# Context projection of a Perceiver layer in two row halves of TensorE, with a shallower key pipeline

### What is the reference?

```python
def rmsnorm(x, gamma):
    norm = jnp.sqrt(jnp.sum(x * x, axis=-1, keepdims=True)) * x.shape[-1] ** (-0.5)
    return x / jnp.maximum(norm, RMS_EPS) * gamma
# x: context (1, 4096, 192); latents: (1, 256, 256); 4 heads of 64
xn = layernorm(x, ln_x_g, ln_x_b)
ln = layernorm(latents, ln_l_g, ln_l_b)
q = ln @ Wq.T
kv = jnp.concatenate([xn @ Wkv.T, ln @ Wlkv.T], axis=1)     # 4096 + 256 rows, 512 channels
k, v = (kv[..., :INNER], kv[..., INNER:])                   # INNER = 256
q, k, v = (split_heads(q), split_heads(k), split_heads(v))
qn = rmsnorm(q, qn_g) * SCALE
kn = rmsnorm(k, kn_g)
attn = jnp.einsum('bhid,bhjd->bhij', qn, kn)
attn = jnp.where(full_mask[:, None, None, :], attn, -jnp.finfo(attn.dtype).max)
attn = jax.nn.softmax(attn, axis=-1)
out = jnp.einsum('bhij,bhjd->bhid', attn, v)                # then @ Wo.T + bo
```

### Which lines change?

The 192 channels are cut into three slices of 64 rows (`CK`, `NCK`) in place of two of 96. Transposed context and weights are held twice over the partitions: partitions 0 to 63 hold what the key half needs, 64 to 127 what the value half needs (the context the same in both). `in_lanes` gives the key product to the upper 64 rows of TensorE and the value product to the lower 64, alternating. The weight loads and the gains go first on the sync queue, now in ten transfers in place of two. The transposed context has a semaphore and two transfers of its own, and the natural one no longer waits for TensorE.

The steps of the pipeline move closer: squares, norm and scale of group g are in step g, the turn of g-2 and the first scores and maxima of g-4. The last groups are drained in another order, with other counts of matmuls that keep the clock, and only one late copy on VectorE. The latent group's first scores are taken from `keyB`. `q_split` uses fewer, wider operations.

```diff
-        ctxt = v(take(2 * 2 * PAIR, parts=CT), "p (s k n) -> p s k n", s=2, k=2)
-        wc = two(take(2 * 512, parts=CT))
+        ctxt = v(take(2 * NCK * PAIR), "p (s k n) -> p s k n", s=2, k=NCK)
+        wc = v(take(NCK * C), "p (k n) -> p k n", k=NCK)
...
+        lane = (slice(0, CK), slice(CK, P))
...
+                load_turned(g, s)
+
+            def load_turned(g, s):
+                for half in lane:
+                    sp.dma_start(ctxt[half, s], cT[bass.ds(g, 1)].rearrange("g p k n -> p (g k) n")
+                                 ).then_inc(sem(f"turned_in{s}"), 16)
...
-            sp.dma_start(wc_raw, v(wkvT, "(k p) n -> p k n", k=2)).then_inc(sem("wc_in"), 16)
-            sp.dma_start(colc, cols_ctx).then_inc(sem("wc_in"), 16)
+            for l, half in enumerate(lane):
+                sp.dma_start(wc_raw[half], v(wkvT, "(k p) n -> p k n", k=NCK)[:, :, l * C:(l + 1) * C]
+                             ).then_inc(sem("wc_in"), 16)
+            for half in lane:
+                at = half.start
+                sp.dma_start(colc[half, 0], cols_ctx[0:CK, 0:3]).then_inc(sem("wc_in"), 16)
+                sp.dma_start(colc[at:at + 32, 1], cols_ctx[CK:, 0:3]).then_inc(sem("wc_in"), 16)
+                sp.dma_start(colc[at + 32:at + CK, 1], cols_ctx[0:32, 1:4]).then_inc(sem("wc_in"), 16)
+                sp.dma_start(colc[half, 2], cols_ctx[32:, 1:4]).then_inc(sem("wc_in"), 16)
...
             def pool_step(g, s):
                 if not isinstance(g, int) or 1 <= g < NPAIR + 1:
                     value_low(g - 1, 1 - s)
-                if not isinstance(g, int) or 2 <= g < NPAIR + 2:
-                    low(g - 2, s)
-                if not isinstance(g, int) or 1 <= g < NPAIR + 1:
-                    scale_keys(g - 1, 1 - s)
+                    low(g - 1, 1 - s)
+                scale_keys(g, s)
...
                     values(g, s)
-                if has(g - 2, NPAIR):
-                    high(g - 2, s)
+                    square(g, s)
+                if has(g - 1, NPAIR):
+                    high(g - 1, 1 - s)
                 if has(g, NPAIR):
-                    square(g, s)
+                    value_high(g, s)
                 if has(g + 1, NCP):
                     deviation(g + 1, 1 - s)
-                if has(g - 1, NPAIR):
-                    key_norm(g - 1, 1 - s)
-                if has(g - 4, NPAIR):
-                    store_keys(g - 4, s)
-                if has(g, NPAIR):
-                    value_high(g, s)
+                key_norm(g, s)
+                if has(g - 2, NPAIR):
+                    store_keys(g - 2, s)
...
-                if has(g - 1, NPAIR):
-                    sum_squares(g - 1, 1 - s)
+                sum_squares(g, s)
                 if has(g + 1, NCP):
                     ctx_aggr(g + 1, 1 - s)
-                if has(g - 1, NPAIR):
-                    key_scale(g - 1, 1 - s)
+                if isinstance(g, int) and g == 5:
+                    group_max(0, 0, 6, 0)
+                if has(g - 4, NPAIR) and not (isinstance(g, int) and g == 4):
+                    group_max(g - 4, g - 4, 6, s)
                 if has(g + 1, NCP):
                     ctx_rstd(g + 1, 1 - s)
-                if has(g - 6, NPAIR):
-                    group_max(g - 6, g - 6, 6, s)
+                key_scale(g, s)
...
+            def in_lanes(dst, stationary, moving):
+
+                for k in range(NCK):
+                    for l, half in enumerate(lane):
+                        ins = pe.matmul(dst[l], stationary[half, k], moving[half, k], start=k == 0, stop=k == NCK - 1)
+                return ins
...
                 for t in range(2):
-                    mine = [src[:, k, t * P:(t + 1) * P] for k in range(2)]
-                    product(bank[s][:, t * C:(t + 1) * C], mine, [w[:, k, 0:C] for k in range(2)])
-                    ins = product(bank[2 + s][:, t * C:(t + 1) * C], mine, [w[:, k, C:2 * C] for k in range(2)])
+                    ins = in_lanes((bank[s][:, t * C:(t + 1) * C], bank[2 + s][:, t * C:(t + 1) * C]),
+                                   ctxt[:, s, :, t * P:(t + 1) * P], wc)
                 ins.then_inc(sem("kv_mm"), 1)
...
-                if has(g - 3, NPAIR):
-                    turn_keys(g - 3, 1 - s)
-                if has(g - 6, NPAIR):
-                    first_scores(g - 6, s)
+                if has(g - 2, NPAIR):
+                    turn_keys(g - 2, s)
+                if isinstance(g, int) and g == 5:
+                    first_scores(0, 0)
+                if has(g - 4, NPAIR) and not (isinstance(g, int) and g == 4):
+                    first_scores(g - 4, s)
...
-            keys_values(last, 0)
+            latent_keys_values(last, 0)
             pe.wait_ge(sem("kraw"), NCP)
-            for g in range(last - 3, last + 1):
-                keep_clock({last - 2: 11, last - 1: 18}.get(g, 0), bank[1])
-                turn_keys(g, g % 2)
-                first_scores(g - 3, (g - 3) % 2)
-            for g in range(last - 2, last + 1):
-                keep_clock(3, bank[1])
-                first_scores(g, g % 2)
+            turn_keys(last - 2, 0)
+            first_scores(last - 4, 0)
+            keep_clock(16, bank[1])
+            turn_keys(last - 1, 1)
+            first_scores(last - 3, 1)
+            keep_clock(4, bank[1])
+            first_scores(last - 2, 0)
+            turn_keys(last, 0)
+            first_scores(last - 1, 1)
+            keep_clock(6, bank[1])
+            latent_scores(last, 0)
```

More of the change, by code:

```diff
@@ L23 @@
 CT = DC // 2
+CK = 64
+NCK = DC // CK
 HEADS = 4
@@ L137, in perceiver_layer @@
         lrw_sb = sb("lrw_sb", [P, 2])
-        small = sb("small", [P, 140])
+        small = sb("small", [P, 184])
         rt = sb("rt", [P, 232])
@@ L204, in perceiver_layer @@
         take, _ = region(wi_res[:].rearrange("p e k n -> p (e k n)"))
-        wc_raw = two(take(2 * 512, parts=CT))
+        wc_raw = v(take(NCK * C), "p (k n) -> p k n", k=NCK)
         lat = two(take(H2 * C))
@@ L212, in perceiver_layer @@
         gqk = take(DH)
-        cmean = take(CT, parts=CT)
-        bfree = two(take(2 * P, parts=CT))
+        cmean = take(P)
+        bfree = v(take(NCK * P), "p (k n) -> p k n", k=NCK)
         take, pos = region(S)
@@ L260, in perceiver_layer @@
         ys_lo = v(take(NP * C, F16), "p (s c) -> p s c", s=NP)
-        colc = small[0:CT, 0:4]
+        colc = v(small[:, 172:172 + 3 * NCK], "p (k o) -> p k o", k=NCK)
         c_st = v(small[:, 8:32], "p (s t n) -> p s t n", s=2, t=2)
@@ L268, in perceiver_layer @@
         ss = two(small[:, 48:64])
-        ksd = two(small[:, 64:80])
+        ksd = v(small[:, 140:172], "p (s n o) -> p s n o", s=2, o=2)
         krm = small[:, 80:88]
@@ L339, in perceiver_layer @@
         cn = v(ctx[0], "(g t p) c -> g p t c", t=2, p=P)
-        cT = v(ctxT, "(k p) (g n) -> g p k n", k=2, g=NCP)
+        cT = v(ctxT, "(k p) (g n) -> g p k n", k=NCK, g=NCP)
+        lane = (slice(0, CK), slice(CK, P))
         @block.sync
@@ L346, in load_ctx @@
                              ).then_inc(sem(f"ctx_in{s}"), 16)
-                sp.dma_start(ctxt[:, s], cT[bass.ds(g, 1)].rearrange("g p k n -> p (g k) n")
-                             ).then_inc(sem(f"ctx_in{s}"), 16)
+                load_turned(g, s)
[3 more added lines that the diff above has]
+                                 ).then_inc(sem(f"turned_in{s}"), 16)
             def reload(g, s):
                 sp.wait_ge(sem("ctx_stats"), g + 1)
+                sp.dma_start(ctxn[:, s], cn[bass.ds(g + 2, 1)].rearrange("g p t c -> p (g t) c")
+                             ).then_inc(sem(f"ctx_in{s}"), 16)
                 sp.wait_ge(sem("kv_mm"), g + 1)
-                load_ctx(g + 2, s)
+                load_turned(g + 2, s)
             def copy_high(g):
@@ L370, in _ @@
                 reload(g, g % 2)
+                if g == 0:
+                    sp.wait_ge(sem("rows_clear"), 1)
+                    sp.dma_start(keyA[DH:DH + 1], key_ones).then_inc(sem("keyA_in"), 16)
+                    sp.wait_ge(sem("mask16_done"), 1)
+                    for h in range(HEADS):
+                        sp.dma_start(keyA[DH + 1:KR, h, :], mask16).then_inc(sem("mrow_in"), 16)
+                if g == 3:
+                    copy_high(0)
             with sp.Fori(2, NCP // 2 - 1) as it:
@@ L373, in _ @@
                     reload(2 * it + s, s)
-                    copy_high(2 * it + s - 4)
-            for g in range(NCP - 6, NPAIR - LATE):
+                    copy_high(2 * it + s - 3)
+            for g in range(NCP - 5, NCP - 1):
                 copy_high(g)
+            sp.wait_ge(sem("keyB_done"), 16 * NPAIR)
+            sp.dma_start(keyA[0:DH, :, NCTX:], keyB[0:DH, :, NCTX:]).then_inc(sem("latent_high"), 16)
             sp.wait_ge(sem("ctx_stats"), NCP)
-            sp.wait_ge(sem("kv_mm"), NPAIR)
+            sp.wait_ge(sem("kv_mm"), NPAIR + 1)
```

(124 more changed lines are left out.)

8 lines of the change are left out of this document (1 added, 7 removed).

### Where does the old version spend its time?

The page is one execution under the profiler, slowest core; times in us unless marked ns, Lnnn a source line. Parts: engine busy times, 40 slices in busy tenths (PEclk is TensorE's granted clock), DMA queues, the critical chain, the costliest instruction groups (busy, mean ns, idle before and its releaser), DMA issues.

```text
span 292.8 us, 6051 instructions
## 1 busy us (share of the span) xinstructions
PE 259.9 (89%) x2150; PEld 198.9 (68%) x2150; DVE 177.1 (60%) x490; ACT 159.6 (54%) x311; POOL 141.8 (48%) x138
## 2 busy tenths in 40 slices
PE   0989699999999789999999979899678899999985
PEld 0578677778877568898997767678456554555652
DVE  2647776777768978889894336487464728322102
ACT  1253777887888859999999980211000313333311
POOL 2866676877878628788887870280021400000000
PEclk9999799999999899999999999999999689999999
DMA  6933215335322980045180717990000001276601
GB/s 199 334 123 112 62 55 143 99 118 143 96 67 56 348 334 3 3 126 180 36 273 3 248 58 230 395 392 8 2 1 0 2 0 45 101 251 221 227 21 36
DMA packets 30369, 37.72 MB, mean 129 GB/s; under 512 B 2244, under 2 KB 26436, under 8 KB 30212
## 3 DMA queue, kind: packets, MB, share of 16 engines
q1 hardware_dynamic: 28736, 34.87, 36.4%
q10 hardware_dynamic: 1608, 2.51, 2.7%
HBM read 35.38 MB, written 0.26 MB: 122 GB/s over the span
## 4 chain that ended last, share of the span: by engine, by line
PE 38%; DVE 18%; ACT 13%; issue 7%; POOL 6%; DVEq 0%; POOLq 0%; ACTq 0%
PE banks L1276 7%; PE banks L1666 6%; ACT S L664 6%; PE banks L1627 5%; PE banks L1283 3%; PE banks L1360 3%; ACT banks L672 3%; PE banks L1444 2%; PE banks L1420 2%; PE banks L1421 2%; POOL S L458 2%; POOL S L453 2%; POOL R L464 2%; DVE small L884 1%; DVE S L895 1%
## 5 line engine op out<-in xcount | busy, mean ns | idle before, releaser
L1276 PE MATMUL banks<-S 96*128 96x256 f32 (+4 forms) x368 | 84.1, 381 | 5.3 <-DVE S L1049 1.9
L1276 PEld LDWEIGHTS banks<-S 96*128 96x128 f32 (+2 forms) x368 | 66.3, 187 | 18.4 <-ACT S L546 4.6
L497 POOL TENSOR_TENSOR S<-S 128x768 f16<-128x768 f32 (+1 forms) x34 | 54.8, 1614 | 18.2 <-ACT S L668 18.2
L895 DVE TENSOR_REDUCE S<-banks 128x2 f32<-128x512 f32 (+1 forms) x68 | 46.0, 686 | 2.6 <-PE banks L1360 1.0
L664 ACT ACTIVATE S<-banks 128x1024 f16<-128x1024 f32 x34 | 35.4, 1040 | 5.4 <-PE banks L1421 5.4
L1420 PE MATMUL banks<-S,R 128*128 128x256 f16 x136 | 31.5, 272 | 2.5 <-DVE S L1004 1.6
L1421 PE MATMUL banks<-S,R 128*128 128x256 f16 x136 | 31.5, 272 | 0.0
L1444 PE MATMUL banks<-R,S 128*128 128x129 f16 x272 | 28.2, 220 | 1.4 <-POOL S L497 1.0
L668 ACT ACTIVATE S<-banks 128x768 f32<-128x768 f32 (+1 forms) x34 | 27.5, 810 | 0.0
L1447 PE MATMUL banks<-R,S 128*128 128x65 f16 x272 | 27.3, 192 | 0.0
L1360 PE MATMUL banks<-R,S 128*128 128x256 f16 (+1 forms) x136 | 26.4, 279 | 0.2 <-DVE S L895 0.2
(11 more groups left out here) (209 smaller groups left out, 444.3 us busy)
## 6 DMA issues: line engine op xcount, KB each, us to landing
R<-in_wo_dram SPq DMA_DIRECT2D x11, 1024.0 KB, 5.9
R<-in_wi_dram SPq DMA_DIRECT2D x6, 1024.0 KB, 12.8
wi_res<-in_wi_dram SPq DMA_DIRECT2D x5, 1024.0 KB, 8.8
S<-in_ctx_dram SPq DMA_DIRECT2D x16, 192.0 KB, 2.7
S<-in_ctxT_dram SPq DMA_DIRECT2D x16, 192.0 KB, 2.7
R<-R SPq DMA_DIRECT2D x13, 128.0 KB
rowv<-in_rows_dram ACTq DMA_DIRECT2D x1, 1280.5 KB, 9.9
S<-in_gates_dram SPq DMA_DIRECT2D x1, 768.0 KB, 4.6
```

The source lines that it names most:

```text
L497: pool.tensor_tensor(p_lo[:, k % PV_RING, 0:n], prob[:, k % PROB_RING, 0:n], p_hi[:, k % PV_RING, 0:n], ALU.subtract).then_inc(sem("plo0_d ...
L895: dve.tensor_reduce(pmax[:, :, bass.ds(i, 1)], v(bank[banks + s], "p (a k) -> p a k", a=2), AX.X, ALU.max).then_inc(sem("max_done"), 1)
L1276: ins = pe.matmul(dst, lhsT[k], rhs[k], start=k == 0, stop=k == n - 1)
```

### What were the times without the change?

| what | value |
|---|---|
| time, median of 3 runs | 294.27 us (293.44 to 295.85) |
| profiled execution: its own time | 294.6 us |
| its span | 292.8 us |
| mean granted TensorE clock | 0.977 of full speed |
| busy: PE / DVE / ACT / POOL | 259.9 / 177.1 / 159.6 / 141.8 us |
| first projection of context starts | 12.16 us |
| last projection (latent group) | 87.51 to 91.13 us |
| first matmul of the attention proper | 104.94 us |

### Faster or slower?

Slower: a run takes 1.6% more time than it did.

The changed kernel takes 299.62 us (median of 4 runs, 298.56 to 300.42), the kernel before 295.06 us in the runs beside it (293.44 to 296.04). The ratio is 1.0158, with a 95% interval of 1.0095 to 1.022: slower by 1.6%. The profiled execution has a span of 298.1 us against 292.8.

What follows compares the result with a forecast made beforehand. The prediction took TensorE as the key stage's tightest engine and ScalarE as the next bound. From 294.3 us it took 6 for the pace, 3.5 for the drain and 1 for the start: 283.8 us, between 277 and 291.5.

Steps and rivals of the forecast that it cites:

- Row halves overlap: Context projection on TensorE: 24 instructions at 0.115 us overlap in two row halves, about 2.8 us a group, not 3.7.
- The way to slower: Row halves take turns: projection 5.5 us, not 3.7, in sixteen groups, about 319 us; slower by over 1% had 0.08.
- The start gains 1 us: Kernel start: shorter projections and fused query split of the first groups bring about 1 us, the transfers' delay mostly hidden.
- the 1.5 us: Kernel start: ten transfers ahead of the context, not two, delay the first projection by perhaps 1.5 us, mostly hidden.
- The pace, 4.38 to 3.85 us: Steady groups of the key stage: 0.53 us less a group, over twelve groups about 6 us.
- the next bound: Key stage after TensorE's need falls to some 3.5 us a group: ScalarE bounds it at 3.7 us.
- The drain, 3.5 us: From latent projection's end to the attention's first matmul: 10.3 us, not 13.8, with fewer groups in flight.
- What comes later only moves ahead: From the first attention matmul on: everything should only move ahead; no term in the sum.

### Why was the prediction wrong?

The prediction was 283.8 us, faster by 3.6%; the changed kernel took 299.62 us, slower than before by 1.6%. The main cause is the start of the kernel: the eight small transfers of the gains and a mask operation held behind a memset made the first raw keys 10.3 us late (26.27 against 15.99 us). With the gains in one transfer alone the kernel took 295.28 us, with the mask made early alone 295.84 us, in place of 299.62; either takes it back to the time of before. With both, and the key copy of the steady part issued earlier, the first raw keys came at 18.12 us, so the two hold 8.2 of the 10.3 us, and the time was 290.75 us. Beside it, the gain on TensorE was hardly turned into pace (4.31 us a group in place of 4.42), since the sync queue, which issues the transfers, set it. The forecast took 1 us off for the start, 6 us for the pace and 3.5 us for the drain. By the traces the first raw keys come 10.3 us later, from there to the last context projection it is 0.9 us less, its end and the latent group's projection give another 1.1, the drain 4.6, and what comes later adds 1.6: together the 5.3 us between the two spans.

- **Row halves overlap: right.** The prediction took 0.115 us for an instruction in a row half (the array's upper or lower 64 rows) from the column halves that a later stage uses. It measured 0.12, and a projection 2.86 us in place of 3.65. The way to slower that it named, halves taking turns, didn't happen: 24 instructions one after the other at 0.23 us would have been 5.5 us. The measured price agrees with the Trainium skill, "TensorEngine Tiling (Array Packing)", section Key Properties, which says that different tiles can load weights and multiply in parallel.

- **The start gains 1 us: wrong, and the costliest step.** The prediction gave the ten transfers of weights and gains 1.5 us and hid most of it behind the latent weights, for which TensorE waited until 17.28. No row stood behind the 1.5 us: the first projection came 6.7 us later (19.01 against 12.28). The eight transfers of gains take 0.4 to 0.6 us of issue each, and the last of them, issued at 6.29 us, landed 6.8 us later. And it compared with the wrong event. The latent weights do not gate the first raw keys, which before started at 15.99 us; the gains do, through scaling, latent norm, weight correction and projection. With one transfer everything up to the attention moved by 3.5 us. The Trainium skill, "DMA: Bandwidth & Descriptors", section Rules for kernel authors, asks to coalesce many small transfers into one. The trace agrees as to the direction; of the 7.5 us by which the scaling came late (13.26 against 5.72), one transfer won back 3.5 with nothing else changed, and 4.1 in the kernel with the other two repairs.

- **The mask operation: not seen.** This is the operation that turns the attention mask into f16. The diff moves it, in a part not printed above, from behind the query norm to a place ahead of the first raw keys. There it fell into GpSimd's memset and took 5.93 us for what takes 0.16 to 0.21 us elsewhere. The trace of before gave a hint: the memset ran from 11.07 to 18.42, and the operation stood at 21.20, behind it. Moved ahead of the memset, with nothing else changed, it brought the first raw keys from 26.27 to 22.44 us. The Trainium skill, "SBUF — State Buffer", section Who interferes with whom, says that copies, casts and `tensor_scalar` in a two-port mode and GpSimd take one port pair for a whole instruction, and the later one stands still. By that rule the operation, if it ran in such a mode (no trace shows the mode), would wait for the end of the memset, and the trace agrees: 26.16 us for the memset, 26.24 for the operation. Other operations of VectorE ran through the same memset at their usual length: with the mask made early, the first raw keys (0.88 us, one f32 input from PSUM) and the context statistics (0.62 us) lie inside it.

- **The pace, 4.38 to 3.85 us: right for the engines, wrong for the kernel.** The prediction went from TensorE straight to ScalarE as the next bound and left out the sync queue (the one that issues the key stage's transfers), on which a group has two transfers of transposed context at 0.65 us of issue each, one of natural context and one key copy. In the changed kernel the key copy stood behind the context transfers, and two groups took 8.73 us, in a loop of projection, issue of three transfers, landing of the copy and first scores. With the copy put first TensorE waited for the context instead (4.07 us a group); with the gains in one transfer, the mask early, the copy first and the transposed context in one transfer a group took 3.87 us, and with the first three of these and the reloads of transposed context left out 3.84, ScalarE busy 9.47 of ten. So 3.85 was the right floor, and the queue kept the kernel 0.44 us above it, in twelve groups about 5 of the 6 us that were forecast (an estimate from these paces).

- **The drain, 3.5 us: right in its direction, somewhat more in size.** It gave 4.6 us, 9.2 against 13.8 (108.60 - 99.42 and 104.94 - 91.13). Which of its edits brought it was not tested.

- **What comes later only moves ahead: not decided.** From the first attention matmul to the end the eight profiled executions took 186.3 to 190.4 us; before had 187.9, the changed kernel 189.5. The slices in which the granted clock is low differ between them. The +1.6 us is within that spread, and no cause is claimed for it.

With the gains in one transfer, the mask early and the key copy first the same change makes the kernel faster: 290.75 us, ratio 0.9811 (0.9772 to 0.985). Two things stay open. One is why a single transfer of the gains still lets the scaling start only at 9.8 us, 4 us later than before, though the weights ahead of it on its queue are the same 384 KB. The other was not tested at all: in a part not printed above the diff also moves five transfers (the ones row and four mask rows of the keys) from ScalarE's queue to the sync queue, where their issue takes 3.4 us between 26.2 and 29.6 us, ahead of the reload for the fourth group. With the three repairs TensorE still waits 1.17 us for that transposed context, at 31.4 us.

### What carries over to other kernels?

When a change makes one engine faster, list for each step of the pipeline also what the DMA queue has to issue, in its order, and follow the loop through issue and landing; here a queue with four entries a step set the pace like an engine. A transfer that gates the first operation is priced by its landing among all loads of the start, and eight tiny ones cost more than one (3.5 us here). When an operation is moved, look at what GpSimd runs at its new place: here 0.2 us of work became 5.9.

### What was not expected of the hardware?

A 32x128 mask operation of VectorE (f16 from uint8) took 5.92 to 5.93 us in three kernels in which it met a GpSimd memset of 7.35 us, and 0.16 to 0.21 us in five in which it did not. In the kernel before, two f16 copies took 2.02 us together while GpSimd worked on keys and values, and their like 0.36 us right after it, here with the rows of VectorE and then those of GpSimd from the timeline of the kernel before. What held the copies was not varied; only the mask operation was moved.

```profile
26.20 2.02 DVE L831 COPY wi_res<-wi_res 128x256 f16<-128x256 f16 x2
...
28.92 0.36 DVE L831 COPY wi_res<-wi_res 128x256 f16<-128x256 f16 x2
...
26.02 1.05 POOL L458 TENSOR_TENSOR S<-S,small 128x512 f32<-128x512 f32 x1 [1.19 <-DVE small L890]
27.03 1.11 POOL L464 TENSOR_TENSOR R<-S,R 128x512 f16<-128x512 f32 x1
```
